# Eight tables looked up and two gathered, instead of ten looked up, in the first chunk of a DLRM tower

## The chip, the cores and the metric

The kernel runs on one core of a Trainium2 chip. A core has engines that run side by side: TensorE (PE, matmuls and transposes; its weight loads are the rows PEld), VectorE (DVE), ScalarE (ACT), GpSimd (POOL) and the sync engine (SP), and 16 DMA engines that move data between HBM and the on-chip SBUF. Matmuls write to PSUM banks, which ACT and DVE empty. The metric is the device time of one launch in microseconds (us), lower is better.

## The reference

2048 samples. For each, 27 embedding rows of 128 floats are fetched by id from 27 tables, all pairwise dot products of the 27 rows are taken (351 of them), 16 dense features are appended, and a three-layer network follows (367 to 512 to 256 to 1). Everything is float32.

```python
e = jnp.stack([tbl_0[ids[:, 0]], ..., tbl_26[ids[:, 26]]], axis=1)   # (2048, 27, 128)
dot_products = jnp.einsum('bnd,bmd->bnm', e, e)
z = dot_products[:, c, r]                                            # the pairs below the diagonal
h = jnp.concatenate([z, dense_ctx], axis=1)
h = jnp.maximum(h @ W_top1 + b_top1, 0.0)
h = jnp.maximum(h @ W_top2 + b_top2, 0.0)
y = h @ W_top3
```

## The kernel before

The batch is cut into 8 chunks of 256 samples, a chunk into two halves of 128. A chunk needs its 27 features as columns in `emb[p]` (p is the chunk's parity), feature-major on 128 partitions. They come in two ways.

- **Gathered tables** (17, among them all large ones). For each half and table, POOL issues one indirect DMA (L445) that fetches 128 rows of 512 B by the ids in `index[p]` into a slice of `rows[g]`. There are five such buffers, g = 0 to 4, of 4, 4, 3, 3 and 3 tables, so a chunk has ten groups k = 0 to 9 (k = 0 to 4 for the first half, 5 to 9 for the second) and 34 indirect DMAs. I write (c, k) for group k of chunk c. Before it refills a buffer, POOL waits until PE has transposed the group that lay in it, five groups earlier (L441). PE transposes a group into `gather_ps` (L475), once its rows have landed, and ACT copies the result to `emb` (L598).
- **Looked up tables** (10, all of 1000 rows). The whole table lies in SBUF as 125 partitions of 8 rows, split in a high and a low part (`table_hi` by ACT, L690; `table_lo` by DVE, L742). DVE compares the ids with row numbers, which gives one-hot matrices (L735), and PE multiplies table and one-hot matrix (L490), 8 rows times two parts, 16 matmuls per table. A unit is 2 rows: two one-hot instructions of DVE and four matmuls; a table has 4 units, a chunk 40. A ring of 4 one-hot buffers links DVE and PE. ACT copies the result to `emb` (L604). The ids come broadcast over the partitions, in 5 parts of 2 tables, `ids_all[part]` (SP, L319).

The pair products of a chunk are 16 "grams" (banks of 8 matmuls, L507; four groups of columns in each), copied out by ACT and DVE (L280), stored to a DRAM scratch by SP with small pieces (L293, four DMAs a half) and loaded back in the shape of layer 1's input (L301). The layers (L524, L536, L544) follow two chunks later.

**Order.** Each engine's queue is fixed by a list of events that every engine walks in the same way. `first_order()` is chunk 0's 40 units with the gathers (0, 0) to (0, 4) mixed in. `half_order(c, 1)` is the gathers (c, 5) to (c, 9), the grams of the first half of chunk c and the first 24 units of chunk c + 1; `half_order(c + 1, 0)` the gathers (c + 1, 0) to (c + 1, 4), the grams of the second half of c, the last 16 units of c + 1 and the layers of chunk c - 1. From chunk 1's second half on, this is a loop of two chunks, and `last_order()` ends it.

**Start.** SP loads the tables one after another through a ring of 4 stages in `emb[1]`: table k waits until the stage of table k - 4 has been split by ACT and DVE (L379). DVE's queue is, for each table, `table_low(k)` and the 8 one-hot instructions of the table's units (L783); then it is four units ahead of PE. POOL's queue is a loop of two chunks from the start (L456): 34 indirect DMAs of chunk 0, then those of chunk 1, and so on. SP sends, for the chunk after next, the ids and the index list (L314, L319) once PE has transposed the group (c, 9) of the chunk before it, and right behind them in its queue the stores of the grams (L293).

Of the kernel before, what the change touches and what calls it, by code (L numbers as in the profile page):

```python
# [63 lines left out]
N_UNITS = N_LOOKUP * UNITS_PER_TABLE  # L64
UNIT_RING = 4
# [51 lines left out]

def first_order():

    return merged(spread([("unit", 0, u) for u in range(N_UNITS)]), spread(gathers_of(0, 0), 0.05, 0.75))  # L120

# [24 lines left out]
def dlrm_tower(nc, dense_t, ids, lookup_ids, tables, w1, b1, w2, b2, w3, y_out):  # L146
# [6 lines left out]
    with ExitStack() as ctx:  # L153
# [48 lines left out]

        usual = tower(z[:, :, :], h1_rest[:, :, :], h2_first[:, :])
# [20 lines left out]
        gather_out = semaphore("gather_out")  # L224
        ids_ready = [semaphore(f"ids_ready{part}") for part in range(ID_PARTS)]
# [83 lines left out]
        def _(sp):  # L309
# [17 lines left out]
            def prefetch_ids(c, part):  # L327

                sp.wait_ge(unit_ready, (c - 1) * N_UNITS + (part + 1) * UNITS_PER_PART)
                settle(sp)  # L330
                load_ids(c, part)
# [45 lines left out]
            for k in range(STAGES, N_LOOKUP):  # L377

                sp.wait_ge(table_hi_ready, k - STAGES + 1)  # L379
                sp.wait_ge(table_lo_ready, k - STAGES + 1)  # L380
                load_table(k)
                if k - 1 < ID_PARTS:
                    load_ids(0, k - 1)
            for part in range(ID_PARTS):
                prefetch_ids(1, part)
# [40 lines left out]
            for part in range(LATE_PART):  # L426
                sp.wait_ge(ids_ready[part], (N_CHUNKS + 1) * 16)
# [4 lines left out]
        def _(pool):  # L432
            def gathers(c, p, use):
# [22 lines left out]
            with pool.Fori(0, N_CHUNKS // 2) as i:  # L456
                gathers(i * 2, 0, i)
                gathers(i * 2 + 1, 1, i)

        @block.tensor  # L460
        def _(pe):
# [17 lines left out]
            def lookup_unit(c, u):  # L479
# [6 lines left out]
                pe.wait_ge(unit_ready, c * N_UNITS + u + 1)  # L486
# [7 lines left out]
                last.then_inc(unit_free, 1)  # L494

# [70 lines left out]
            for what, c, k in first_order():  # L566
                if what == "gather":
                    gather(c, k)
                else:
                    if c == 0 and k % UNITS_PER_TABLE == 0:  # L570
# [13 lines left out]
        def _(act):  # L584
# [15 lines left out]
            def copy_lookup(c, p, k):  # L600

                act.wait_ge(unit_free, c * N_UNITS + (k + 1) * UNITS_PER_TABLE + UNIT_RING)
# [98 lines left out]
            for what, c, k in first_order():  # L701
                table, part = divmod(k, UNITS_PER_TABLE)
                if what == "gather":
                    copy_gather(c, c, k)
                elif part == UNITS_PER_TABLE - 1:
# [15 lines left out]
        def _(dve):  # L721
            dve.sem_inc(gram_out_dve, GRAM_FREE)

            def make_unit(c, u):

                k, part = divmod(u, UNITS_PER_TABLE)
                if u % UNITS_PER_PART == 0:

                    dve.wait_ge(ids_ready[u // UNITS_PER_PART], (c + 1) * 16)

                dve.wait_ge(unit_free, c * N_UNITS + u + 1)
# [43 lines left out]
            for k in range(N_LOOKUP):  # L775
# [8 lines left out]
                for u in range(k * UNITS_PER_TABLE, (k + 1) * UNITS_PER_TABLE):  # L784
                    make_unit(0, u)
# [60 lines left out]
```

## Time and profile before

| | us |
|---|---|
| median of 3 runs (lowest, highest) | 400.56 (400.27, 402.21) |
| the profiled execution's own time | 402.34 |
| its span, first to last instruction | 400.5 |
| PE busy | 366.1 (91%) |
| POOL busy | 269.4 (67%), of which L445 268.6 in 272 indirect DMAs, and 79.5 between them as "issue" |
| DVE busy | 255.7 (64%) |
| ACT busy | 147.3 (37%) |

The profile is one execution. What is outside of its span (402.34 against 400.5) stays as it is. "Issue" is idle time of an engine for which the profile shows no one it waited for. The chain that ended last is 75% PE, and POOL and its gathers are in it for a few per cent, at two places: around 104 us and from 335 us on. Busy shares say little here, since the start (table loads), the long middle part and the tail have different limits.

### The profile page before, as it was taken

What the parts mean: (1) busy time and instruction counts of PE and PEld (TensorE: products, weight loads), DVE (VectorE), ACT (ScalarE), POOL (GpSimd) and SP (SyncE); (2) the same over time, 40 slices, a digit from 0 to 9 for tenths busy, and PEclk for the clock granted to TensorE, in tenths of its full rate; (3) what the DMA queues carried; (4) which work ended last, traced back from release to release, by engine and by line L of the source; (5) the groups of instructions that cost most, each with busy time, mean ns of one, the idle gap of its engine ahead of it and who ended that gap; (6) DMA issues with size and microseconds to landing.
All of it is one profiled execution on the core that took longest, in us unless ns stands there. A gap on an engine that the chain in (4) does not pass through costs nothing.

```text
span 400.5 us, 9199 instructions
## 1 busy us (share of the span) xinstructions
PE 366.1 (91%) x3024; PEld 348.8 (87%) x3024; DVE 255.7 (64%) x751; ACT 147.3 (37%) x318; POOL 269.4 (67%) x279
## 2 busy tenths in 40 slices
PE   0767699999989999999999999999999999988587
PEld 0756599999989999989998999999998999887555
DVE  3789988798862787458763886378754887232010
ACT  2435333333333434333433335243434334343123
POOL 5777657777777777777777777777777777770000
PEclk9999999999999999999999999999999999998889
DMA  7999531853455327542555227532654246432300
GB/s 180 240 246 227 160 107 50 193 112 100 133 120 110 92 54 171 120 101 60 143 113 109 84 64 178 120 88 52 165 109 98 77 104 146 85 92 45 58 17 0
DMA packets 69932, 45.29 MB, mean 113 GB/s; under 512 B 54854, under 2 KB 58310, under 8 KB 69911
## 3 DMA queue, kind: packets, MB, share of 16 engines
q1 hardware_dynamic: 59577, 26.86, 28.9%
q0 software_dynamic: 8704, 17.84, 18.4%
q10 hardware_dynamic: 1630, 0.31, 0.5%
q8 instruction: 12, 0.20, 0.2%
q14 instruction: 9, 0.07, 0.1%
HBM read 39.02 MB, written 5.98 MB: 112 GB/s over the span
## 4 chain that ended last, share of the span: by engine, by line
PE 75%; DMA 9%; POOL 4%; DVE 4%; issue 3%; ACT 2%; SPq 1%; ACTq 1%; POOLq 0%
PE lookup_ps L490 32%; PE gram_ps L507 22%; PE layer_ps L524 7%; PE layer_ps L536 7%; PE gather_ps L475 6%; POOL rows L445 4%; DMA emb<-tbl 3%; DMA emb<-w 2%; DVE one_hot L735 2%; DMA rows<-tbl,index 2%; PE layer_ps L544 2%; DVE table_lo L742 1%; DMA gram_dram<-gram 1%; SPq L371 1%; SPq L325 1%
## 5 line engine op out<-in xcount | busy, mean ns | idle before, releaser
L445 POOL DMA_INDIRECT rows<-tbl,index x272 | 268.6, 987 | 89.7 <-issue 79.5
L735 DVE TENSOR_SCALAR one_hot<-ids_all,row_number 125x256 fp32r<-125x256 int32 x648 | 201.6, 370 | 81.7 <-PE lookup_ps L490 79.4
L490 PE MATMUL lookup_ps<-one_hot,table_hi 125*128 125x256 f32 x640 | 178.5, 309 | 20.3 <-DVE one_hot L735 20.3
L490 PE MATMUL lookup_ps<-one_hot,table_lo 125*128 125x256 f32 x640 | 161.5, 282 | 0.0
L490 PEld LDWEIGHTS lookup_ps<-one_hot,table_hi 125*128 125x128 f32 x640 | 122.7, 192 | 26.3 <-issue 21.9
L490 PEld LDWEIGHTS lookup_ps<-one_hot,table_lo 125*128 125x128 f32 x640 | 122.8, 192 | 0.2
L507 PE MATMUL gram_ps<-emb 128*108 128x108 f32 x1024 | 118.4, 261 | 1.4 <-issue 0.8
L507 PEld LDWEIGHTS gram_ps<-emb 128*108 128x108 f32 x1024 | 110.6, 177 | 2.2 <-issue 1.0
L598 ACT ACTIVATE emb<-gather_ps 128x384 f32<-128x384 f32 (+1 forms) x80 | 42.8, 534 | 41.2 <-PE gather_ps L475 34.1
L604 ACT ACTIVATE emb<-lookup_ps 128x256 f32<-128x256 f32 x80 | 30.7, 384 | 63.6 <-PE lookup_ps L490 63.6
L280 ACT COPY gram<-gram_ps 108x432 f32<-108x432 f32 x64 | 33.3, 520 | 55.1 <-PE gram_ps L507 52.9
L280 DVE COPY gram<-gram_ps 108x432 f32<-108x432 f32 x64 | 38.5, 602 | 18.1 <-PE gram_ps L507 16.1
L475 PE MATMUL gather_ps<-identity,rows 128*128 128x128 f32 x272 | 43.3, 275 | 4.2 <-DMA rows<-tbl,index 3.8
L475 PEld LDWEIGHTS gather_ps<-identity,rows 128*128 128x128 f32 x272 | 31.9, 142 | 5.2 <-DMA rows<-tbl,index 4.5
L524 PE MATMUL layer_ps<-z_hi,w_hi 128*128 128x256 f32 (+2 forms) x96 | 27.4, 285 | 1.9 <-DVE z_lo L749 1.9
L524 PE MATMUL layer_ps<-z_lo,w_hi 128*128 128x256 f32 (+2 forms) x96 | 27.1, 283 | 0.0
L524 PE MATMUL layer_ps<-z_hi,w_lo 128*128 128x256 f32 (+2 forms) x96 | 27.1, 282 | 0.0
L536 PE MATMUL layer_ps<-z,w_sb 128*128 128x256 f32 x84 | 22.3, 405 | 4.4 <-ACT z L636 4.4
L536 PEld LDWEIGHTS layer_ps<-z,w_sb 128*128 128x128 f32 x84 | 16.7, 205 | 7.0 <-ACT z L636 4.6
L636 ACT ACTIVATE z<-layer_ps,b_sb 128x256 f32<-128x256 f32 x21 | 9.1, 473 | 34.6 <-PE layer_ps L524 26.3
L524 PEld LDWEIGHTS layer_ps<-z_hi,w_hi 128*128 128x128 f32 (+2 forms) x96 | 18.3, 191 | 2.4 <-issue 2.4
L524 PEld LDWEIGHTS layer_ps<-z_lo,w_hi 128*128 128x128 f32 (+2 forms) x96 | 18.4, 192 | 0.0
(36 smaller groups left out, 115.9 us busy)
## 6 DMA issues: line engine op xcount, KB each, us to landing
ids_all<-lookup_ids SPq DMA_DIRECT2D x44, 256.0 KB
gram_dram<-gram SPq DMA_DIRECT2D x62, 91.1 KB
emb<-tbl SPq DMA_DIRECT2D x10, 448.0 KB
rows<-tbl,index POOLq DMA_INDIRECT x272
z<-gram_dram SPq DMA_DIRECT2D x14, 117.0 KB
z<-gram_dram SPq DMA_DIRECT2D x7, 104.0 KB
emb<-w SPq DMA_DIRECT2D x3, 192.0 KB
emb<-tbl SPq DMA_DIRECT2D x10, 52.0 KB
```

Of the source, the lines that this page charges most:

```text
L280: copy(gram[h][:, :, :, t:t + T_PER_BANK], src).then_inc(done, 1)
L445: pool.indirect_dma_start(rows[g][:, j * DIM:(j + 1) * DIM], None, tables[f], bass.IndirectOffsetOnAxis(index[p][:, h, f:f + 1], 0)).then_ ...
L475: last = nc.tensor.transpose(gather_ps[k % GATHER_BANKS][:, j * P:(j + 1) * P], rows[g][:, j * DIM:(j + 1) * DIM], identity[:, :])
L490: last = nc.tensor.matmul(lookup_ps[k % LOOKUP_BANKS], table[:, k, row, :], one_hot[u % UNIT_RING][:, r, :], start=(row == 0 and table is ...
L507: last = nc.tensor.matmul(gram_ps[b % 2][0:COLS, t * COLS:(t + 1) * COLS], group, group, start=True, stop=True)
L524: last = nc.tensor.matmul(layer_ps[bank][:, j * CHUNK:(j + 1) * CHUNK], w_half[0:K_ROWS[k], k, o * P:(o + 1) * P], z_half[0:K_ROWS[k], k, ...
L536: last = nc.tensor.matmul(layer_ps[o][:, 0:CHUNK], w2_sb[:, k, o * P:(o + 1) * P], to.h1[k], start=(k == 0), stop=(k == o1_tiles - 1))
L544: last = nc.tensor.matmul(layer_ps[0][0:1, 0:CHUNK], w3_sb[:, k:k + 1], to.h2[k], start=(k == 0), stop=(k == o2_tiles - 1))
L598: nc.scalar.activation(dst, src, ACT.Copy).then_inc(gather_out, 1)
L604: nc.scalar.activation(emb[p][:, :, len(GATHER) + k, :], src, ACT.Copy).then_inc(lookup_out, 1)
L636: last = nc.scalar.activation(to.h1[o], layer_ps[bank][:, j * CHUNK:(j + 1) * CHUNK], ACT.Relu, bias=b1_sb[:, o:o + 1])
L735: last = nc.vector.tensor_scalar(one_hot[u % UNIT_RING][:, r, :], table_ids, row_number[0:LOOKUP_PARTS, row:row + 1], None, ALU.is_equal)
```

## The change

In chunk 0, two of the ten tables (`EXTRA`, the last two of the order, features 25 and 26) are gathered instead of looked up. `FIRST_LOOKUP` is 8, `HALVES` is 2.

- **POOL** issues four more indirect DMAs, two tables for each half, between the groups (0, 4) and (0, 5). Their rows go to `h1_rest` and `h2_first`, which the layers first write in chunk 2's part of the order. POOL's loop now begins at chunk 2, chunks 0 and 1 are written out.
- **PE** leaves out 8 units of chunk 0 (32 matmuls) and does four transposes instead, after the units of the eight tables, into the banks of the lookups. The wait for the last two tables' split stands now ahead of `half_order(1, 0)`.
- **DVE** leaves out the 16 one-hot instructions of these units. It still splits all ten tables, since the later chunks look all of them up. **ACT** does two copies of 256 columns where it did two copies of 256 columns for the two tables.
- **SP** doesn't load part 4 of chunk 0's ids, and loads part 4 of chunk 1's ids at once after the tables. Its order otherwise stays.
- The gathers (0, 0) to (0, 4) are spread over 0.05 to 0.85 of the shorter first part.

```diff
+FIRST_LOOKUP = N_LOOKUP - HALVES
+EXTRA = list(range(FEATURES - HALVES, FEATURES))
+FIRST_UNITS = FIRST_LOOKUP * UNITS_PER_TABLE
...
 def first_order():
-    return merged(spread([("unit", 0, u) for u in range(N_UNITS)]), spread(gathers_of(0, 0), 0.05, 0.75))
+    order = merged(spread([("unit", 0, u) for u in range(FIRST_UNITS)]), spread(gathers_of(0, 0), 0.05, 0.85))
+    return order + [("extra", 0, h) for h in range(HALVES)]
...
+        extra_rows = [h1_rest[:, 0, :], h2_first[:, :]]
...
-                if k - 1 < ID_PARTS:
+                if (k - 1) * TABLES_PER_PART < FIRST_LOOKUP:
                     load_ids(0, k - 1)
-            for part in range(ID_PARTS):
+            for part in range(FIRST_LOOKUP // TABLES_PER_PART, ID_PARTS):
+                load_ids(1, part)
+            for part in range(FIRST_LOOKUP // TABLES_PER_PART):
                 prefetch_ids(1, part)
...
+            def gather_extra(h):
+                for j, n in enumerate(EXTRA):
+                    pool.indirect_dma_start(
+                        extra_rows[h][:, j * DIM:(j + 1) * DIM], None, tables[ORDER[n]],
+                        bass.IndirectOffsetOnAxis(index[0][:, h, ORDER[n]:ORDER[n] + 1], 0)).then_inc(extra_in[h], 16)
...
                 for k in range(N_GATHERS):
                     h, g = divmod(k, len(SLOTS))
+                    if k == len(SLOTS):
+                        for extra in extras:
+                            gather_extra(extra)
...
-            with pool.Fori(0, N_CHUNKS // 2) as i:
-                gathers(i * 2, 0, i)
-                gathers(i * 2 + 1, 1, i)
+            gathers(0, 0, 0, range(HALVES))
+            gathers(1, 1, 0)
+            with pool.Fori(0, N_CHUNKS // 2 - 1) as i:
+                gathers(i * 2 + 2, 0, i + 1)
+                gathers(i * 2 + 3, 1, i + 1)
...
+            def extra(h):
+                pe.wait_ge(extra_in[h], 16 * len(EXTRA))
+                pe.wait_ge(lookup_out, FIRST_LOOKUP + h + 1)
+                for j in range(len(EXTRA)):
+                    last = nc.tensor.transpose(lookup_ps[h][:, j * P:(j + 1) * P],
+                                               extra_rows[h][:, j * DIM:(j + 1) * DIM], identity[:, :])
+                last.then_inc(extra_done, 1)
...
-            run(0, 0, first_steps)
+            run(0, 0, half_order(0, 1))
+            pe.wait_ge(table_hi_ready, N_LOOKUP)
+            pe.wait_ge(table_lo_ready, N_LOOKUP)
+            run(0, 0, half_order(1, 0))
...
+            def copy_extra(h):
+                act.wait_ge(extra_done, h + 1)
+                dst = emb[0][:, h * HALF_LANE:(h + 1) * HALF_LANE, EXTRA[0]:EXTRA[-1] + 1, :]
+                src = lookup_ps[h].rearrange("d (f t s) -> d f t s", f=len(EXTRA), s=GROUP)
+                nc.scalar.activation(dst.rearrange("d t f s -> d f t s"), src, ACT.Copy).then_inc(lookup_out, 1)
...
                 table_low(k)
-                for u in range(k * UNITS_PER_TABLE, (k + 1) * UNITS_PER_TABLE):
-                    make_unit(0, u)
+                if k < FIRST_LOOKUP:
+                    for u in range(k * UNITS_PER_TABLE, (k + 1) * UNITS_PER_TABLE):
+                        make_unit(0, u)
```

**POOL's queue from its start**, before (the row of DMAs is group (0, 0); a group and a REGISTER_ALU alternate from there on):

```order
L454 AFFINE_SELECT identity<-identity 128x128
L456 UNCONDITIONAL_BRANCH
L456 ISA
L441 ISA
L445 DMA rows<-tbl,index 128x128 x4
L441 REGISTER_ALU
```

and now, up to the first group of chunk 2 (`h_rest` and `h_first` are the two buffers of the layers):

```order
L486 AFFINE_SELECT identity<-identity 128x128
L477 DMA rows<-tbl,index 128x128 x17
L458 DMA h_rest<-tbl,index 128x128 x2
L458 DMA h_first<-tbl,index 128x128 x2
L477 DMA rows<-tbl,index 128x128 x51
L490 UNCONDITIONAL_BRANCH
L490 ISA
L473 ISA
L477 DMA rows<-tbl,index 128x128 x4
```

Four DMAs stand ahead of the 51 that end chunks 0 and 1, and the jump into the loop stands behind them instead of at the start.

**DVE's queue at the last tables** (tables 7, 8 and 9), before:

```order
L742 TENSOR_TENSOR table_lo<-emb,table_hi 125x1024
L735 TENSOR_SCALAR one_hot<-ids_all,row_number 125x256 x8
L742 TENSOR_TENSOR table_lo<-emb,table_hi 125x1024
L735 TENSOR_SCALAR one_hot<-ids_all,row_number 125x256 x8
L742 TENSOR_TENSOR table_lo<-emb,table_hi 125x1024
L735 TENSOR_SCALAR one_hot<-ids_all,row_number 125x256 x28
L280 COPY gram<-gram_ps 108x108x4
```

and now:

```order
L801 TENSOR_TENSOR table_lo<-emb,table_hi 125x1024
L794 TENSOR_SCALAR one_hot<-ids_all,row_number 125x256 x8
L801 TENSOR_TENSOR table_lo<-emb,table_hi 125x1024 x2
L794 TENSOR_SCALAR one_hot<-ids_all,row_number 125x256 x20
L300 COPY gram<-gram_ps 108x108x4
```

Tables 8 and 9 are split back to back, and the first one-hot of chunk 1 stands 16 one-hots earlier.

## Rows read from the trace of the kernel before

**Rows 1.** Busy time by stretch: PE, PEld, DVE, ACT, POOL, granted clock, DMA share, GB/s.
```profile
40.00:50.00 10.00, 6.92 (x44) 5.82 (x44) 10.00 (x28) 3.15 (x5) 6.62 (x7) 1.00 0.59 161
160.00:200.00 40.00, 40.00 (x344) 38.71 (x343) 26.44 (x83) 15.19 (x35) 30.41 (x31) 1.00 0.44 106
```

**Rows 2.** DVE in order of time: start, us, instruction, count, idle before and releaser.
```profile
42.58 1.27 DVE L742 TENSOR_TENSOR table_lo<-emb,table_hi 125x1024 fp32r<-125x1024 f32 x1
43.77 2.64 DVE L735 TENSOR_SCALAR one_hot<-ids_all,row_number 125x256 fp32r<-125x256 int32 x8
46.33 1.27 DVE L742 TENSOR_TENSOR table_lo<-emb,table_hi 125x1024 fp32r<-125x1024 f32 x1
47.52 6.11 DVE L735 TENSOR_SCALAR one_hot<-ids_all,row_number 125x256 fp32r<-125x256 int32 x22
```

**Rows 3.** Chain that ended last, in order of time: start, us, engine and line.
```profile
52.34 0.44 PE gather_ps L475 x4
...
87.22 0.44 PE gather_ps L475 x4
...
91.58 0.44 PE gather_ps L475 x4
...
99.69 0.33 PE gather_ps L475 x3
...
106.82 5.04 DMA rows<-tbl,index
...
207.31 4.32 PE layer_ps L524 x36
...
251.20 4.32 PE layer_ps L524 x36
...
358.94 2.78 DMA rows<-tbl,index
```

**Rows 4.** POOL in order of time, one indirect DMA each.
```profile
47.59 0.94 POOL L445 DMA_INDIRECT rows<-tbl,index  x1 [0.30 <-issue]
53.58 0.95 POOL L445 DMA_INDIRECT rows<-tbl,index  x1 [5.04 <-PE gather_ps L475]
56.08 1.75 POOL L445 DMA_INDIRECT rows<-tbl,index  x1 [0.30 <-issue]
...
79.85 0.95 POOL L445 DMA_INDIRECT rows<-tbl,index  x1 [0.30 <-issue]
...
84.97 0.95 POOL L445 DMA_INDIRECT rows<-tbl,index  x1 [0.30 <-issue]
...
93.03 0.94 POOL L445 DMA_INDIRECT rows<-tbl,index  x1 [0.30 <-issue]
...
98.05 0.95 POOL L445 DMA_INDIRECT rows<-tbl,index  x1 [0.30 <-issue]
...
101.82 0.95 POOL L445 DMA_INDIRECT rows<-tbl,index  x1 [0.30 <-issue]
...
106.82 0.95 POOL L445 DMA_INDIRECT rows<-tbl,index  x1 [0.30 <-issue]
...
141.19 0.97 POOL L445 DMA_INDIRECT rows<-tbl,index  x1 [0.30 <-issue]
```

**Rows 5.** PE in order of time, the transposes of groups (2, 0) and (2, 1).
```profile
106.75 0.60 PE L475 MATMUL gather_ps<-identity,rows 128*128 128x128 f32 x4
...
111.90 0.66 PE L475 MATMUL gather_ps<-identity,rows 128*128 128x128 f32 x4 [1.58 <-DMA rows<-tbl,index]
```

**Rows 6.** The sync engine's DMA issues in order of time.
```profile
105.26 1.69 SPq L319 DMA_DIRECT2D ids_all<-lookup_ids  x3
107.17 5.14 SPq L293 DMA_DIRECT2D gram_dram<-gram  x4
```

**Rows 7.** Busy time by stretch, columns as in rows 1.
```profile
108.00:112.00 4.00, 2.42 (x24) 2.21 (x23) 2.56 (x8) 1.22 (x3) 3.01 (x4) 1.00 0.86 232
...
364.00:368.00 4.00, 4.00 (x27) 4.00 (x27) 0.78 (x2) 1.02 (x2) 0.00 (x0) 0.58 0.21 24
```

More of the change, by code:

```diff
@@ L115, in layers_of, with units_before, ids_loads @@
     return [(layer, c, None) for layer in LAYERS]
+def units_before(c):
+    if isinstance(c, int) and c == 0:
+        return 0
+    return c * N_UNITS - (N_UNITS - FIRST_UNITS)
+def ids_loads(c, part):
+    return c + 1 if part * UNITS_PER_PART < FIRST_UNITS else c
 def first_order():
-    return merged(spread([("unit", 0, u) for u in range(N_UNITS)]), spread(gathers_of(0, 0), 0.05, 0.75))
+    order = merged(spread([("unit", 0, u) for u in range(FIRST_UNITS)]), spread(gathers_of(0, 0), 0.05, 0.85))
+    return order + [("extra", 0, h) for h in range(HALVES)]
 def half_order(c, h):
@@ L224, in dlrm_tower @@
         gather_out = semaphore("gather_out")
+        extra_in = [semaphore(f"extra_in{h}") for h in range(HALVES)]
+        extra_done = semaphore("extra_done")
         ids_ready = [semaphore(f"ids_ready{part}") for part in range(ID_PARTS)]
@@ L327, in prefetch_ids @@
             def prefetch_ids(c, part):
-                sp.wait_ge(unit_ready, (c - 1) * N_UNITS + (part + 1) * UNITS_PER_PART)
+                sp.wait_ge(unit_ready, units_before(c - 1) + (part + 1) * UNITS_PER_PART)
                 settle(sp)
@@ L426, in _ @@
             for part in range(LATE_PART):
-                sp.wait_ge(ids_ready[part], (N_CHUNKS + 1) * 16)
+                sp.wait_ge(ids_ready[part], ids_loads(N_CHUNKS, part) * 16)
             sp.wait_ge(index_ready[N_CHUNKS % 2], (N_CHUNKS // 2 + 1) * 16)
@@ L432, in _, with gathers @@
         def _(pool):
-            def gathers(c, p, use):
+            def gather_extra(h):
[3 more added lines that the diff above has]
+                        bass.IndirectOffsetOnAxis(index[0][:, h, ORDER[n]:ORDER[n] + 1], 0)).then_inc(extra_in[h], 16)
+            def gathers(c, p, use, extras=()):
                 pool.wait_ge(index_ready[p], (use + 1) * 16)
@@ L484, in lookup_unit @@
                     pe.wait_ge(lookup_out, c * N_LOOKUP + k + 1)
-                pe.wait_ge(unit_ready, c * N_UNITS + u + 1)
+                pe.wait_ge(unit_ready, units_before(c) + u + 1)
                 for r in range(UNIT_ROWS):
@@ L568, in _ @@
                     gather(c, k)
+                elif what == "extra":
+                    extra(k)
                 else:
-                    if c == 0 and k % UNITS_PER_TABLE == 0:
+                    if k % UNITS_PER_TABLE == 0:
                         pe.wait_ge(table_hi_ready, k // UNITS_PER_TABLE + 1)
@@ L600, in copy_lookup @@
             def copy_lookup(c, p, k):
-                act.wait_ge(unit_free, c * N_UNITS + (k + 1) * UNITS_PER_TABLE + UNIT_RING)
+                act.wait_ge(unit_free, units_before(c) + (k + 1) * UNITS_PER_TABLE + UNIT_RING)
                 src = lookup_ps[k % LOOKUP_BANKS].rearrange("d (t s) -> d t s", s=GROUP)
                 nc.scalar.activation(emb[p][:, :, len(GATHER) + k, :], src, ACT.Copy).then_inc(lookup_out, 1)
+            def copy_extra(h):
[3 more added lines that the diff above has]
+                nc.scalar.activation(dst.rearrange("d t f s -> d f t s"), src, ACT.Copy).then_inc(lookup_out, 1)
             def split_high(c, k, to, ready, reads):
@@ L704, in _ @@
                     copy_gather(c, c, k)
+                elif what == "extra":
+                    copy_extra(k)
                 elif part == UNITS_PER_TABLE - 1:
@@ L727, in make_unit @@
                 if u % UNITS_PER_PART == 0:
-                    dve.wait_ge(ids_ready[u // UNITS_PER_PART], (c + 1) * 16)
-                dve.wait_ge(unit_free, c * N_UNITS + u + 1)
+                    dve.wait_ge(ids_ready[u // UNITS_PER_PART], ids_loads(c, u // UNITS_PER_PART) * 16)
+                dve.wait_ge(unit_free, units_before(c) + u + 1)
                 table_ids = ids_all[u // UNITS_PER_PART][0:LOOKUP_PARTS, k % TABLES_PER_PART, :]
```

## The prediction, written before the changed kernel was run

> **What bounds the kernel now.** I read busy time by stretch first. From 40 to 50 us DVE is busy all of the time and PE 6.92 of 10; in the long middle part PE is busy 40.00 of 40 at a granted clock of 1.00 [rows 1]. So the start hangs on DVE (which itself follows the table loads until about 35 us), the middle on PE: one chunk lasts 251.20 - 207.31 = 43.89 us from layer 1 to layer 1 [rows 3]. The view of POOL in order of time then shows a second engine that is as full as PE, though its busy share is 67%: its indirect DMAs start 0.95 + 0.30 = 1.25 us after each other with no larger gap from 53.58 us until the last one at 358.94. 34 of them take at least 42.5 us of a 43.89 us chunk. The one hole is 5.04 us before group (1, 0) at 53.58, where POOL has finished chunk 0 at 47.59 + 0.94 = 48.53 and waits until PE has transposed (0, 5) [rows 4].
>
> The question is then where PE and POOL meet. In the chain, PE hands over to POOL and to a gather that lands after 5.04 us, at 106.82 us [rows 3]: PE arrived at group (2, 1) at 111.90 - 1.58 = 110.3 us and waited 1.58 us for its rows [rows 5]. Until there PE had been faster than POOL, since the first two chunks carry no layers. After it PE stands still for nothing until the last groups. **So whatever PE wins in chunk 0 comes to (2, 1) as a longer wait, unless the rows of (2, 1) land earlier.** That is the point on which I build the sum.
>
> **PE and DVE in chunk 0.** Removed are 16 one-hots of DVE: two times 8 after the last two splits, 46.33 - 43.77 = 2.56 us for eight of them [rows 2]. DVE splits table 8 from 42.58 and would split table 9 right behind, 2 x 1.19 us (43.77 - 42.58), and would begin chunk 1's one-hots at 45.0. Three units of 0.64 us (2.56 / 4) come before (0, 5) in PE's order, so the third is ready at 46.9. Before, chunk 1's one-hots began after eight at 6.11 / 22 = 0.278 us, at 49.7, and the third unit was ready at 51.4; PE was at (0, 5) at 52.34, 0.9 us later [rows 2, 3]. Now 47.8. **PE is 4.6 us earlier at (0, 5)**, not 5.1: while POOL rested the one-hots took 0.278 us instead of 0.32, and POOL no longer rests. PE's own 32 matmuls lie beside DVE's work and cost nothing. The added waits of PE (rows of the extra groups, a free lookup bank, copies of the first grams' last columns) have everything of the next half queued behind them, and cost nothing as I see it: the extra DMAs are issued 20 us earlier, and ACT's two copies end before DVE has the third unit. The other two waits (splits of tables 8 and 9) end at 45.0, long before PE comes to `half_order(1, 0)`. SP's ids for chunk 1 have one load more ahead of them and one less long before; part 0 of them must land by 45.0, which I take as just met; each tenth that it is late comes off the 4.6.
>
> **POOL in chunk 0.** Four more indirect DMAs at 1.25 = 5.0 us go in front of (0, 5). All later groups of the chunk move by that, and chunk 0 ends at 53.5. PE is then long past (0, 5), so no wait is left, and (1, 0) starts at 53.8 instead of 53.58: **POOL is 0.25 us later** from here. The hole of 5.04 us is what hides the four; with any price above 1.26 us each it comes through. Bounds for one: 1.25, and 1.75 + 0.30 = 2.05, the longest row (56.08, beside a run of one-hots) [rows 4]. I take the former, because almost all rows are there, and because up to 42 us POOL's times and its neighbours on DVE don't change, only what it fetches.
>
> A rule of the Trainium skill speaks against a price of 1.25 ("SBUF — State Buffer", section "SBUF: two separate sides"): VectorE and GpSimd share a pair of SBUF ports under an exclusive lock, and the one that comes second "fully blocks", so that GpSimd's descriptors aren't written meanwhile. The trace agrees so far as some rows are longer beside DVE's work, by 0.8 us at most. What it would give at its worst is a rival of its own below.
>
> **The walk to (2, 1).** I take for each group the start of its last DMA plus 0.25 us, plus 2.8 us until PE can go on, as at the very end (358.94 and 2.78) [rows 3], and compare with PE.
> (1, 5): 79.85 + 3.05 = 82.9; PE 87.22 - 4.6 = 82.6. It waits, 4.3 early. (1, 6): 84.97 + 3.05 = 88.0; PE 91.58 - 4.3 = 87.3. It waits, 3.6 early. (1, 8): 93.03 + 3.05 = 96.1; PE 99.69 - 3.6 = 96.1, just in time ((1, 7) and (1, 9) have a little more room). (2, 0): 101.82 + 3.05 = 104.9; PE 106.75 - 3.6 = 103.2. It waits, 1.9 early. (2, 1): PE arrives at 110.3 - 1.9 = 108.4. The rows come at 106.82 + 0.25 + 2.8 = 109.9 if nothing is in the way, and at 106.82 + 0.25 + 5.04 = 112.1 if they take as long as before [rows 3 to 5].
> Why 5.04 before? SP's three loads of ids (256 KB each) at 105.26 and the gram stores in small pieces from 107.17 for 5.14 us lay over this group [rows 6]. Both follow PE's transposes of (1, 9), and so come about 3.6 us earlier: the ids leave the group, the stores cover it from 103.6 to 108.7. I know no row for stores without ids, and take the middle between the ends, 111.0. PE goes on **0.9 us earlier** than at 111.90 (range -0.2 to +2.0).
>
> **To the end.** From there PE is dense and the same, so it stays 0.9 early if rows never fail it, and POOL must bring its last group 0.9 us earlier instead of 0.25 later, because the tail begins with these rows. It can: it took 141.19 - 98.05 = 43.1 us for chunk 2, less than PE's 43.89 [rows 4, 3], and only later settled at PE's step without one visible wait, through slightly longer DMAs. I take that POOL's excess depends on where it stands to DVE's work and that it falls in step with PE again. Sum: 402.34 - 0.9 = 401.4 for the profiled execution (span 399.6); the profiled one lay 1.8 above the median of the runs, so **399.7 us** against 400.56, a gain of 0.2%. A measurement of this kernel can tell about 0.5% (2.0 us) from no change, so this is "the same". Of 4.6 us won in the first chunk 3.7 end in waits for rows.
>
> **Rivals.**
> *POOL paces the end (0.2).* PE's gain at (2, 1) is real, but POOL doesn't catch up: its last rows come 0.25 late, and the kernel takes 400.8. For it: POOL has no gap at all. Against it: the 43.1 us above.
> *The extra DMAs, or the first entry to POOL's loop, cost more than the hole holds (0.15). Slower.* The place is POOL's queue before (2, 1): four at up to 2.05 us are 3.2 us more, and the jump into code that hasn't run now stands right ahead of (2, 0), where POOL has nothing to spare. From 0.9 us more the kernel is slower than before, from 2.9 us more by over 0.5%. At 3.2: 399.7 + 3.2 = 402.9. Half of it, 401.3, is likelier.
> *Each extra DMA stands still for a whole split of DVE (0.02). Slower.* 1.27 us each [rows 2], 4 x 1.27 = 5.1 us more on POOL: 399.7 + 5.1 = 404.8. No row of POOL shows so long a stop, 0.8 us over the usual is the most. That is the lock of the page named above, at its worst.
> *The clock (0.1).* PE now waits about 2.6 us at (2, 1) instead of 1.58. Then it was busy 2.42 of 4 us and the clock stayed at 1.00 (2.4 GHz); at 364 to 368 us, after the last waits for rows, the granted clock was 0.58, most of the stretch at 1.2 GHz [rows 7]. Such a stretch behind (2, 1) would cost 4 x (1 - 0.58) = 1.7 us of PE: 401.4.
> *More comes through (0.12). Faster.* The rows of (2, 1) land after 2.8 us (2.0 early) and POOL's overlong DMAs before it vanish: 42 from 53.58 to 106.82 + 0.95 took 54.2 us instead of 42 x 1.25 = 52.5, another 1.7. Together 3.7: 396.9. Half of it, 398.7, is as likely.
> *PE was never held by POOL (0.03).* Then all 4.6 come through: 396.0. The wait of 1.58 us speaks against it.
> *The forecast's own case* has 0.38: 398.6 to 400.8, by the two ends at (2, 1).
>
> **Chances and range.** Faster than 398.56: half of the faster rival, all of the last, and a little of the forecast's own case, 0.13. Slower than 402.56: a third of the POOL rival, all of the one behind it, the clock together with a bad landing, 0.09. The rest, 0.78, is within 0.5%. The range that leaves out 2 in 10: 398.3 to 402.2.
>
> **What the profile after would show.** Right: POOL's hole before (1, 0) gone and its start near 53.8; (0, 5) on PE near 47.8; PE waiting for rows at (1, 5), (1, 6), (2, 0), and more than 2 us at (2, 1), which starts near 111.0; a chunk still 43.9 us; the last DMA of POOL near 358.0. Wrong: (1, 0) starting after 54.5; one of the four, or the one after the loop's entry, with a gap or over 1.5 us; one-hots waiting for ids at 45 us; a granted clock under 1 before 360 us; or (2, 1) with no wait at all, which would mean that POOL isn't what holds PE there.

## The result: 3.3% slower, and the profile after

| | before | changed |
|---|---|---|
| median of 10 runs each, us | 400.96 | 413.85 |
| lowest, highest | 399.53, 403.56 | 412.47, 417.44 |
| own time of the profiled execution, its span | 402.34, 400.5 | 414.69, 412.9 |

The ratio is 1.0328 (95% interval 1.0292 to 1.0363). The prediction had 399.7 us, with a range up to 402.2: it missed by 14 us, and on the other side. The two spans differ by 12.4 us, and the question is where these lie.

**The start is close to the forecast up to 55 us, and then the gain is gone.** POOL in order of time, in the changed kernel (columns as in [rows 4]; L458 are the extra DMAs, L477 the usual ones):

```profile
27.09 1.65 POOL L458 DMA_INDIRECT h_rest<-tbl,index  x1 [0.30 <-PE gather_ps L509]
...
31.54 1.26 POOL L458 DMA_INDIRECT h_first<-tbl,index  x1 [0.30 <-PE gather_ps L509]
...
43.12 1.96 POOL L477 DMA_INDIRECT rows<-tbl,index  x1 [0.30 <-issue]
...
55.38 0.94 POOL L477 DMA_INDIRECT rows<-tbl,index  x1 [0.30 <-issue]
```

The hole of 5.04 us before (1, 0) [rows 4] is gone. The four extra DMAs and their pauses of 0.3 us take 31.54 + 1.26 + 0.30 - 27.09 = 6.0 us instead of 5.0, another one takes 1.96, and (1, 0) starts at 55.38 instead of 53.8 as forecast. The longer ones all start while DVE splits a table:

```profile
26.69 1.23 DVE L801 TENSOR_TENSOR table_lo<-emb,table_hi 125x1024 fp32r<-125x1024 f32 x1 [0.79 <-ACT table_hi L747]
...
30.75 1.23 DVE L801 TENSOR_TENSOR table_lo<-emb,table_hi 125x1024 fp32r<-125x1024 f32 x1 [0.40 <-ACT table_hi L747]
...
41.85 2.40 DVE L801 TENSOR_TENSOR table_lo<-emb,table_hi 125x1024 fp32r<-125x1024 f32 x2
```

At 27.09, 31.54 and 43.12 the splits have 0.83, 0.44 and 1.13 us to go, and the DMAs take 0.70, 0.31 and 1.01 us more than the usual 0.95. The last of them is the change's own doing, since it puts two splits back to back. This is read from the rows; no run moved a split alone.

The chain of the changed kernel on the way to (2, 1) (start, us, what; see [rows 3]):

```profile
47.26 0.85 PE gather_ps L509 x4
...
101.58 0.91 POOL rows L477
102.84 4.06 DMA rows<-tbl,index
```

PE is at (0, 5) at 47.26 (before 52.34, forecast 47.8). At 106.94 it starts (2, 0), after a wait for its data. PE in order of time from there, columns as in [rows 5]:

```profile
106.94 0.69 PE L509 MATMUL gather_ps<-identity,rows 128*128 128x128 f32 x4 [1.85 <-DMA rows<-tbl,index]
...
111.98 0.60 PE L509 MATMUL gather_ps<-identity,rows 128*128 128x128 f32 x4
```

(2, 1) starts at 111.98, before at 111.90 [rows 5]: of 5 us won nothing is left. Busy time by stretch, changed kernel, columns as in [rows 1]:

```profile
40.00:50.00 10.00, 8.33 (x50) 7.56 (x51) 8.47 (x22) 3.12 (x6) 7.87 (x8) 0.83 0.69 198
108.00:112.00 4.00, 4.00 (x28) 4.00 (x27) 2.05 (x5) 0.96 (x3) 3.08 (x4) 0.64 0.84 168
160.00:200.00 40.00, 35.40 (x272) 33.91 (x271) 20.75 (x65) 12.19 (x28) 30.55 (x32) 0.91 0.36 85
183.00:188.00 5.00, 4.70 (x23) 4.70 (x24) 4.12 (x13) 0.00 (x0) 3.78 (x5) 0.50 0.19 52
183.00:190.00 7.00, 6.70 (x37) 6.70 (x37) 5.24 (x16) 0.94 (x2) 5.24 (x6) 0.55 0.18 49
277.00:283.00 6.00, 4.77 (x29) 4.77 (x30) 4.67 (x16) 0.31 (x1) 1.42 (x2) 0.72 0.12 30
```

In the first row DVE has 1.5 of 10 us free, where it had none, and PE's granted clock is 0.83, where it was 1.00 [rows 1]. From 108 to 112 us PE is busy all the time at a granted clock of 0.64, partly at 1.2 GHz, right behind the wait. It needs 5.04 us from (2, 0) to (2, 1), where before it needed 110.3 - 106.75 = 3.55.

**The 12 us come later, in two pieces.** Layer 1 in the chain of the changed kernel, for chunks 0 to 5:

```profile
119.62 4.32 PE layer_ps L568 x36
...
163.70 4.33 PE layer_ps L568 x36
...
215.18 4.32 PE layer_ps L568 x36
...
259.00 4.32 PE layer_ps L568 x36
...
308.86 4.32 PE layer_ps L568 x36
...
352.75 4.32 PE layer_ps L568 x36
```

The steps are 44.08, 51.48, 43.82, 49.86 and 43.89 us; before, they were 43.83 to 43.89, as the one in [rows 3]. Two of the steps are 7.6 and 6.0 us too long. In the first of them the chain goes through this:

```profile
175.75 0.03 issue
175.78 0.06 DVEq L850
175.84 0.12 issue
175.96 0.34 DVE one_hot L794
176.30 2.39 issue
178.69 0.09 DVEq L850
178.78 3.86 issue
182.63 0.13 DVE one_hot L794
```

L850 is the loop statement of DVE's queue. The end of its body is reached, DVE stands for 2.39 us, runs one register instruction of L850, and stands for another 3.86, with nobody that it waits for. DVE in order of time says the same:

```profile
175.69 0.61 DVE L794 TENSOR_SCALAR one_hot<-ids_all,row_number 125x256 fp32r<-125x256 int32 x2 [1.04 <-PE lookup_ps L524]
182.63 3.62 DVE L794 TENSOR_SCALAR one_hot<-ids_all,row_number 125x256 fp32r<-125x256 int32 x12 [6.33 <-issue]
...
270.98 0.62 DVE L794 TENSOR_SCALAR one_hot<-ids_all,row_number 125x256 fp32r<-125x256 int32 x2 [1.05 <-PE lookup_ps L524]
277.56 3.40 DVE L794 TENSOR_SCALAR one_hot<-ids_all,row_number 125x256 fp32r<-125x256 int32 x12 [5.96 <-issue]
```

and so does PE:

```profile
183.30 0.58 PE L524 MATMUL lookup_ps<-one_hot,table_hi 125*128 125x256 f32 x1 [4.60 <-DVE one_hot L794]
...
278.23 0.58 PE L524 MATMUL lookup_ps<-one_hot,table_hi 125*128 125x256 f32 x1 [4.18 <-DVE one_hot L794]
```

PE, which is four units behind DVE, uses them up and then stands for 4.60 and 4.18 us. Behind the first wait the granted clock is 0.50, all at 1.2 GHz, from 183 to 188 us, and 0.55 from 183 to 190 (above), which costs 7 x 0.45 = 3.2 us more: 4.6 + 3.2 = 7.8, near the 7.6 of the first piece. Around the second it is 0.72 from 277 to 283 us: 4.18 + 6 x 0.28 = 5.9, of 6.0. The kernel before has neither: its stretch from 160 to 200 us is 40.00 busy at 1.00 [rows 1], now 35.40 at 0.91, and DVE, at the same place of its queue, goes on without a stop:

```profile
175.41 2.33 DVE L735 TENSOR_SCALAR one_hot<-ids_all,row_number 125x256 fp32r<-125x256 int32 x8 [1.05 <-PE lookup_ps L490]
```

What could such a stop be? The page's part on DMA queues has one line for the queue that brings DVE's code, first before, then changed (packets, MB, share):

```profile
q14 instruction: 9, 0.07, 0.1%
```

```profile
q14 instruction: 20, 0.16, 0.1%
```

The packets are 8 KB each (0.16 MB / 20). That queue serves more than DVE, so the count alone doesn't say whose code it was. Their times say more. This is the same part of the page for the stretch from 170 to 190 us of the changed kernel:

```profile
q14 instruction: 3, 0.02, 0.3%
```

In the kernel before, this stretch has no such packet. From 170 to 268 us there are 5 and from 268 to 365 us another 5, one set for each jump back, where the kernel before has none from 162 to 361 us.

### The profile page after: what moved, and what is told of

Same layout as the page of the kernel before. It is cut to its first block, busy times and chain, and to the rows that moved or that the text cites. A ratio compares the mean times of both kernels' runs of the same rounds, so it can differ in the third digit from the quotient of the medians.

```text
span 412.9 us, 9101 instructions
## 1 busy us (share of the span) xinstructions
PE 370.0 (90%) x2996; PEld 351.9 (85%) x2996; DVE 253.2 (61%) x735; ACT 147.3 (36%) x318; POOL 274.8 (67%) x283
## 4 chain that ended last, share of the span: by engine, by line
PE 77%; DMA 9%; issue 5%; DVE 4%; ACT 2%; POOL 2%; ACTq 1%; SPq 1%; DVEq 0%; POOLq 0%
PE lookup_ps L524 30%; PE gram_ps L551 23%; PE layer_ps L568 7%; PE layer_ps L580 7%; PE gather_ps L509 7%; DMA emb<-tbl 6%; DVE one_hot L794 2%; PE layer_ps L588 2%; DMA rows<-tbl,index 2%; DVE table_lo L801 2%; POOL rows L477 2%; DMA gram_dram<-gram 1%; ACT table_hi L747 1%; SPq L345 0%; ACT z_hi L669 0%
## 5 line engine op out<-in xcount | busy, mean ns | idle before, releaser
L477 POOL DMA_INDIRECT rows<-tbl,index x272 | 269.2, 990 | 90.5 <-issue 79.1
L794 DVE TENSOR_SCALAR one_hot<-ids_all,row_number 125x256 fp32r<-125x256 int32 x632 | 199.0, 373 | 99.1 <-PE lookup_ps L524 77.8
L551 PE MATMUL gram_ps<-emb 128*108 128x108 f32 x1024 | 120.1, 263 | 1.6 <-issue 0.8
L551 PEld LDWEIGHTS gram_ps<-emb 128*108 128x108 f32 x1024 | 112.5, 179 | 2.4 <-ACT emb L648 1.0
L300 ACT COPY gram<-gram_ps 108x432 f32<-108x432 f32 x64 | 33.3, 520 | 54.7 <-PE gram_ps L551 54.2
L509 PE MATMUL gather_ps<-identity,rows 128*128 128x128 f32 x272 | 44.5, 280 | 9.0 <-DMA rows<-tbl,index 8.3
```

The costliest lines, as they stand in the source:

```text
L300: copy(gram[h][:, :, :, t:t + T_PER_BANK], src).then_inc(done, 1)
L477: pool.indirect_dma_start(rows[g][:, j * DIM:(j + 1) * DIM], None, tables[f], bass.IndirectOffsetOnAxis(index[p][:, h, f:f + 1], 0)).then_ ...
L509: last = nc.tensor.transpose(gather_ps[k % GATHER_BANKS][:, j * P:(j + 1) * P], rows[g][:, j * DIM:(j + 1) * DIM], identity[:, :])
L551: last = nc.tensor.matmul(gram_ps[b % 2][0:COLS, t * COLS:(t + 1) * COLS], group, group, start=True, stop=True)
L794: last = nc.vector.tensor_scalar(one_hot[u % UNIT_RING][:, r, :], table_ids, row_number[0:LOOKUP_PARTS, row:row + 1], None, ALU.is_equal)
```

## The experiments

**The theory (A in the expectations):** DVE's loop lies at another place of its code, since 17 instructions ahead of it are gone, and at that place the jump back finds its target no longer on the chip and waits for code. **Rivals:** something that the change adds holds DVE or changes its pace (the extra gathers, two tables split back to back, a part of the ids loaded at another time); or the code of another engine (ScalarE's, POOL's) moved. A second question (P) is what is left of the gain in chunk 0 once the stops are gone, and whether POOL's pace takes it.

The position is counted in DVE's instructions as the trace shows them, those that execute ahead of the first one of the loop. It was 206 before and is 189 in the changed kernel; the body has 291 and 292. An error of this count that all kernels share would move every position alike and not their distances. Most experiments move the loop by idle increments of an unused semaphore, which cost DVE no work (n of them move it by n - 1):

```diff
+        dve_pad = semaphore("dve_pad")
...
+            for _ in range(20):
+                dve.sem_inc(dve_pad, 1)
```

### Moving the loop in the changed kernel

> The changed kernel with 20 semaphore increments that nobody waits for put into VectorE's queue at the start, where it waits for the first table anyway. They move VectorE's loop back to about the place in its code that it had before the change; no work is changed. Theory A (place of the code): the 6.3 and 6.0 us in which VectorE stood at its loop's back edge go, the extra instruction transfers at that time go, and the time is about 400.5 (399.5 to 401.5), as the changed kernel was before 160 us no slower than the old one. Theory B (the two stalls are waits for data or semaphores that the new order made late): nothing changes, 413 to 414. Theory C (the loop body is one instruction longer, 292 instead of 291, and that is what no longer fits): 413 to 414 too.

402.48 us, ratio 1.0026 (0.9997 to 1.0056), span 399.7. The median is 1 us above the range expected, as the kernel before is above its usual one in these runs (401.96). 12 us are gone with 20 instructions that do nothing. DVE at its jump:

```profile
175.55 2.33 DVE L795 TENSOR_SCALAR one_hot<-ids_all,row_number 125x256 fp32r<-125x256 int32 x8 [1.06 <-PE lookup_ps L525]
```

There is no stop, and q14 has 10 packets. All that the change adds is still there, so the rival that blames it is out for these 12 us.

> The changed kernel with 8 idle semaphore increments instead of 20. Theory A: the outcome is one of the two levels, about 400.5 or about 413, and tells on which side of 8 instructions the boundary lies; nothing in between. If the stall grew or shrank with the number of instructions, the time would be near 408.

A single run: 401.37 us, span 399.6, no stop. Position 196 is enough.

> The changed kernel with 2 idle semaphore increments in VectorE's queue (one is merged by the build, so its code before the loop is 190 instructions instead of 189). In the changed kernel's trace the loop's first instruction starts 2.9 us after the jump back and the second 3.9 us after the first, as if the first were the last in a block of code of 8192 bytes (128 instructions, the size of the instruction transfers). Theory A (place, with blocks of 128): one instruction more puts the loop's first instruction at the head of the next block, both stalls go, 400 to 402.5. Theory D (the stall has to do with how much code of VectorE there is, and eases by degrees): 411 to 414, little changed by one instruction.

403.39 us, ratio 1.0062 (1.0031 to 1.0094), span 401.6. The loop begins at 190 instead of 189, **one instruction later, and both stops are gone**, here at the first jump:

```profile
177.48 2.33 DVE L795 TENSOR_SCALAR one_hot<-ids_all,row_number 125x256 fp32r<-125x256 int32 x8 [1.06 <-PE lookup_ps L525]
```

Its time is 0.9 us above the range expected, and its span 1.9 us above that with 20: PE is at (2, 1) at 112.27 there and at 110.46 with 20.

### The same position without the change

This one leaves out 16 of chunk 0's one-hots in the kernel before, so the looked-up values of four tables are wrong there, and puts the loop at 190, next to the changed kernel's 189, which I took for the same place:

```diff
-                for r in range(UNIT_ROWS):
+                for r in range(1 if skip else 0, UNIT_ROWS):
...
-                    make_unit(0, u)
+                    make_unit(0, u, k in (1, 2, 3, 4))
```

> The kernel before, with 16 of VectorE's 80 one-hot instructions in chunk 0 left out (the first of each unit of tables 1 to 4), so the output of these tables is wrong; POOL, PE and SP keep their order. VectorE's code before its loop is 16 instructions shorter, nearly as in the changed kernel (190 against 189), and its loop body keeps its 291 instructions. Theory A (place): two stalls of about 6 us at VectorE's back edges and 411 to 414. Theory B (late data of the new order) and theory C (length of the body): no stall, 398 to 401.

401.43 us, ratio 0.9986 (0.9955 to 1.0016), span 401.6, q14 at 9: **no stop, theory A missed in this form.** The loop begins at 190 here and at 189 in the changed kernel. If code comes in blocks, a block could just begin at 190. A packet of 8 KB would hold 128 instructions if each has 64 bytes, which is a guess here and is tested below with 129 increments. So the theory became: blocks of 128 instructions with an edge at 190 (62, 190, 318, 446, ...). The one-instruction run above was made to test it. At 189 the loop covers four blocks and its first instruction is the last of one; at 190 it covers three.

> The kernel before with 17 idle semaphore increments in VectorE's queue at the start: a control of what the padding itself costs, with the loop a little further on in the code and, by theory A, not yet at the next boundary. All theories: 400.5 to 401.5, no stall at the back edges.

402.61 us, ratio 1.0014 (0.9979 to 1.0049), span 399.8: the idle instructions themselves cost nothing that these runs can tell, at position 222. (The time is above the range expected, again with 401.96 for the kernel before.)

The next leaves out 36 one-hots (all tables but the first, one of the two in each unit), for position 170: four blocks, but with 20 instructions of the first block still ahead.

```diff
-                    make_unit(0, u)
+                    make_unit(0, u, k > 0)
```

> The kernel before with 36 one-hots left out (the first of each unit of tables 1 to 9 in chunk 0, so these tables' output is wrong): 170 instructions before the loop, 291 in it. Theory A (the loop touches four blocks of 128 instead of three, which it does for 155 to 189 before it): a stall after each of the two jumps back, at least the 2.9 us of the first block, and 403 to 412. Theory E (only a loop whose very first instruction ends a block stalls): no stall, 398 to 402.

398.3 us, ratio 0.9931 (0.9903 to 0.996), span 396.1, so the time missed what was expected. The stop is there, but once per jump and not twice, q14 has 19 packets, and the chain shows it:

```profile
170.56 2.52 issue
173.09 0.09 DVEq L790
173.17 0.05 issue
173.22 0.10 DVE one_hot L735
```

What I hadn't counted is that fewer one-hots bring chunk 0 forward: POOL starts (1, 0) at 49.4 and PE is at (2, 1) at 105.5, 6.4 us earlier than before. Of these 3.0 are left at (7, 0), 324.92 against 327.92. A wait of 0.75 us for rows at 150.26, before the first jump, took some 0.9 of the other 3.4. Layer 1 is in the chain at 157.94, 203.25, 247.07 and 292.08, so the steps over the two jumps are 45.31 and 45.01 instead of 43.89: two jumps with one stop each cost this kernel 1.4 + 1.1 = 2.5 us, a fifth of what the changed kernel pays for two jumps with two stops each.

### Is it this edge, and nothing else of the change?

> The changed kernel with 129 idle increments in VectorE's queue (128 more instructions than in the changed kernel, 317 before the loop instead of 189): the loop's first instruction again ends a block of 128, one block further on. Theory A: both stalls are back, 2.9 and 3.9 us at each of two jumps, the transfers of instructions on the queue go from 10 to about 20 again, and the time is 12 to 13 us over the kernels with 2 to 20 such instructions: 412 to 416, of which up to 2 us may be the start made later by the increments themselves. Rival (fewer instructions of VectorE before the loop are worse, whatever the place): 400 to 404.

412.62 us, ratio 1.0288 (1.0253 to 1.0323), q14 at 21. Position 317 is 189 + 128, again the last of a block, and the stops are back, 20 instructions having taken them away and 129 having brought them back:

```profile
180.52 3.62 DVE L795 TENSOR_SCALAR one_hot<-ids_all,row_number 125x256 fp32r<-125x256 int32 x12 [6.30 <-issue]
```

The cleanest test is the kernel before with 112 such instructions (206 + 111 = 317), which has nothing of the change:

> The kernel before the change with 112 idle increments of a semaphore put ahead of VectorE's work, nothing else: 317 instructions then stand ahead of VectorE's loop, as in the run of the changed kernel with 129 of them. Theory (code blocks; the place of the loop decides, the change itself is innocent): two stalls of some 6 us at VectorE's jump back, near 176 and 271 us, q14 with some 19 to 21 transfers, and 412 to 416 us, 11 to 15 us over the kernel before. Rival (it needs something else of the change, the extra gathers or ScalarE's and POOL's new code, besides the place): no stall, q14 at 9 or 10, and 400 to 403 us; a delay of VectorE's start by some microseconds can raise that to 406.

415.45 us, ratio 1.0337 (1.0291 to 1.0383), span 413.2, q14 at 20. **The kernel before loses as much as the change lost, by idle instructions alone:**

```profile
176.83 0.65 DVE L736 TENSOR_SCALAR one_hot<-ids_all,row_number 125x256 fp32r<-125x256 int32 x2 [1.07 <-PE lookup_ps L491]
183.70 3.78 DVE L736 TENSOR_SCALAR one_hot<-ids_all,row_number 125x256 fp32r<-125x256 int32 x12 [6.22 <-issue]
```

> The changed kernel with 20 idle semaphore increments at the start of ScalarE's queue instead of VectorE's: a control for whether moving anything a little at the start is what helped. Theory A (VectorE's own code): the stalls stay, 411 to 416. Rival (any small shift in time or of another engine's code helps): about 401.

The same 20 increments on ScalarE instead: 411.59 us (a single run), span 409.8, q14 at 20, stops of DVE stay (5.10 us as "issue" at 181.32). It is the place of DVE's own code that decides, not that of ScalarE's.

### What the change is worth without the stops

The extra gathers left out, with the padding of 20 kept; PE transposes a constant instead, so two features of chunk 0 are wrong:

```diff
-            gathers(0, 0, 0, range(HALVES))
+            gathers(0, 0, 0)
...
-                pe.wait_ge(extra_in[h], 16 * len(EXTRA))
```

> The changed kernel with 20 increments (no stall), without its four extra indirect DMAs: PE transposes a constant in place of their rows, so the output of the two tables is wrong; everything else stays. Theory P (POOL holds PE at (2, 1), and the four DMAs are what takes the gain): POOL has no wait for (0, 5) and starts chunk 1 near 48.8 instead of 54.7 us, PE passes (2, 1) about 5 us earlier, and the time is 395 to 397. Rival (something else in chunk 0 or later holds PE, such as the ids or the landing of the rows): 399 to 401, as with the four DMAs.

397.65 us, ratio 0.9899 (0.987 to 0.9928), a little above what was expected. The ratio is 1.3% under that with the DMAs (1.0026), while the two profiled spans differ by 399.7 - 397.6 = 2.1 us only. POOL starts (1, 0) at 50.6 instead of 54.7, and PE is at (2, 1) at 107.81 instead of 110.46. (Expected were 48.8, and about 5 us instead of these 2.7.) So the four DMAs weren't free: they filled POOL's hole and more, and their price stands at (2, 1).

Half of the change, one table gathered with two extra DMAs and nine looked up (position 198; SP's loads of the ids for chunk 1 are in the old order again):

```diff
-FIRST_LOOKUP = N_LOOKUP - HALVES
-EXTRA = list(range(FEATURES - HALVES, FEATURES))
+FIRST_LOOKUP = N_LOOKUP - 1
+EXTRA = FEATURES - 1
```

> One table is gathered in chunk 0 instead of two (two extra indirect DMAs, nine tables looked up); 198 instructions of VectorE before its loop, so no stall at the back edges by theory A. POOL has finished chunk 0 and both extras at 48.5 + 2.5 + 0.3 = 51.3 us, and PE transposes group (0, 5) about 2.5 us earlier than before, at 49.8, which lets POOL go on at 51.0. So the two meet, the first DMA of chunk 1 starts 2.2 us earlier than before instead of 1 to 2 us later, and if POOL is what holds PE at (2, 1), the kernel gains up to 2.2 us: 398.5 to 399.5 where before has 400.6. If POOL doesn't hold PE, it gains half of what two tables gain, and two tables gained nothing: 400 to 401.

399.86 us, ratio 0.9963 (0.9937 to 0.9988), span 397.9. The medians differ by 1.2 us, where up to 2.2 were expected. It is **the fastest of the kernels that compute everything**, 0.1 to 0.6% ahead of before. POOL starts (1, 0) at 51.8, 1.8 us earlier than before. PE's wait for the rows of (2, 1), in this kernel and then in the changed kernel with 20 idle instructions:

```profile
108.26 0.92 PE L507 MATMUL gather_ps<-identity,rows 128*128 128x128 f32 x4 [2.08 <-DMA rows<-tbl,index]
```

```profile
110.46 0.66 PE L510 MATMUL gather_ps<-identity,rows 128*128 128x128 f32 x4 [2.16 <-DMA rows<-tbl,index]
```

Before, the wait was 1.58 and the clock stayed [rows 5, 7]. Here it is over 2 us, and the stretch from 110 to 116 us in the kernel with 20 idle instructions, against the one without the extra gathers, shows a lower clock:

```profile
110.00:116.00 6.00, 5.54 (x38) 5.54 (x39) 2.04 (x6) 1.43 (x3) 4.48 (x6) 0.72 0.56 118
```

```profile
110.00:116.00 6.00, 6.00 (x59) 6.00 (x58) 4.66 (x14) 2.49 (x6) 4.70 (x5) 1.00 0.57 121
```

Granted 0.72 is 6 x 0.28 = 1.7 us of lost PE time. With the padding PE is 1.4 us earlier than before at (2, 1), and layer 1 of chunk 0 is at 119.73, before at 119.60: the clock has taken all of it. The kernel with one extra table starts (2, 1) 3.6 us early and keeps 2.1 of it, the one without the extra DMAs 4.1 and keeps 4.1, at a clock of 1.00.

**A longer wait doesn't always lower the clock.** In the kernel with ScalarE's increments PE waits as long, at (1, 5) and at (2, 0), and the clock stays:

```profile
84.17 0.44 PE L510 MATMUL gather_ps<-identity,rows 128*128 128x128 f32 x2 [2.16 <-DMA rows<-tbl,index]
107.05 0.44 PE L510 MATMUL gather_ps<-identity,rows 128*128 128x128 f32 x2 [2.43 <-DMA rows<-tbl,index]
```

```profile
84.00:90.00 6.00, 5.83 (x53) 5.69 (x54) 3.56 (x11) 2.44 (x5) 4.63 (x5) 1.00 0.54 141
107.00:113.00 6.00, 5.72 (x52) 5.51 (x53) 3.40 (x10) 2.41 (x5) 4.48 (x6) 1.00 0.82 185
```

The kernel with 8 increments waits 2.64 us at (2, 0) and is granted 1.00 from 107 to 113 us too. So of the six kernels with a wait of 1.85 us or more in chunks 1 and 2, four paid for it with the clock and two didn't. What decides between them no run shows.

The start of the changed kernel therefore comes out differently in each of its padded forms. Layer 1 of chunk 0 is in the chain at 117.73 us with 129 increments (no wait for rows, and no fall of the clock), at 118.60 with ScalarE's, at 118.88 with 8, at 119.62 in the changed kernel itself, at 119.73 with 20 and at 121.56 with 2. Before, it was at 119.60. From one profile each, what the change is worth at this point lies between 1.9 us won and 2.0 lost.

## Why the prediction was wrong, step by step

- **"From there PE is dense and the same, so it stays 0.9 early": wrong, and this is the step that cost 12 us.** It took for granted that nothing else changes in the long middle part. I had looked at jumps, but only at the one that the diff moves (POOL's first entry into its loop, where the next DMA starts 1.5 us after the one before, 0.3 more than usual), and not at what 17 missing instructions do to the place of DVE's loop. What the runs showed in its place: at this loop's two jumps back DVE stood for 6.33 and 5.96 us, PE for 4.60 and 4.18, and the two chunks took 7.6 and 6.0 us more than 43.89. The rival "slower" had 0.15 with 403 us at its upper end, for extra DMAs and POOL's jump; the mechanism that came true was in none of the rivals.
- **A rule on such jumps.** The Trainium skill ("Runtime: NRT & Kernel Launch", section "Instruction fetch mechanics") states that an engine holds only a small window of code that is refilled in blocks, and a taken branch whose target is outside of the window forces a fetch before execution goes on. The mechanism agrees with these runs. The block of 16 KiB or 256 instructions that the same section of the Trainium skill gives doesn't agree for DVE: here the packets are 8 KB, and 189 and 317, 128 apart, both stop while 190, 198, 208 and 222 don't. The measurement decides.
- **POOL in chunk 0: right mechanism, size too small.** Forecast (1, 0) at 53.8; it came at 55.4, and at 54.7 with the padding. The extra DMAs took 1.5 each in the changed kernel, the value that I took, 1.25, was the lower bound, and with 20 increments they did take 1.25. What I put at nothing is the DMA beside the two splits in a row: 1.96 us there, 1.97 with 20 increments, which with its pause of 0.30 is above my upper bound of 2.05. The rival in which each extra DMA stands still for a whole split of DVE (0.02) was priced at 5.1 us. A smaller form of it came true: two of the extra DMAs and the one beside the two splits were longer by about what the split had left, 0.70 + 0.31 + 1.01 = 2.0 us. I also read the row at 56.08 as lying beside one-hots; DVE starts a copy of the grams there, at 56.07.
- **PE in chunk 0: right in its places, less so in its sizes.** 47.3 against a forecast of 47.8 at (0, 5), and waits for rows at (1, 5), (1, 6) and (2, 0) as in the walk. But PE came to (1, 5) at 84.95 - 1.68 = 83.3 instead of 82.6, behind a granted clock of 0.57 from 46 to 50 us, its wait there was 1.68 instead of 0.3, and the longest wait was at (2, 0) and not at (2, 1), where there was none.
- **(2, 1) at 111.0, 0.9 early: wrong in size.** It came at 111.98, in the range given (-0.2 to +2.0). Two terms made it up: the rows of (2, 0), whose last DMA started 0.8 us later than forecast (102.84 against 102.07) and took 4.06 us instead of 2.8; and the clock behind that wait.
- **The clock rival (0.1) came true in the changed kernel, at (2, 0) instead of (2, 1).** It isn't a term that one can count on, since in two of the padded kernels the clock stayed behind waits as long. In the kernel with 20 idle instructions, where the code stops are gone, it takes the 1.4 us that PE is early at (2, 1). Its ratio is 1.0026 (0.9997 to 1.0056) where the forecast was a gain of 0.2%; both are "the same" by the bound of 0.5%. Its span is 399.7, the forecast's 399.6, but layer 1 of chunk 0 at 119.73 shows that this isn't the forecast's gain.
- **That POOL's lateness doesn't come through to the end: right in that kernel.** With the padding, (1, 0) is 1.15 us late and the last DMA of POOL starts at 359.07, before at 358.94.
- The two pieces are 7.6 + 6.0 = 13.6 us, and the spans differ by 12.4: the tail gives about 1 us back. Before, PE waited 1.15 us for the last rows, and the 64 matmuls of the last grams behind it took 8.34 us, with the clock of 0.58 [rows 7]. In the changed kernel PE doesn't wait for these rows, and the same matmuls take 6.98; some of this is lost again later in the tail.

## What to carry to other kernels

An edit that adds or removes instructions ahead of an engine's loop moves the loop in that engine's code, and this can cost more than the edit is worth: count the instructions ahead of each loop and the loop's length in every engine's queue, not only in the one that the diff is about. A change that loses time as "issue" right behind a loop statement is not to be judged before some idle instructions have been put ahead of that loop. And what is won ahead of a wait for data makes that wait longer, and the clock can make it cost PE a second time: it fell behind such waits in four of six kernels here, by 1.4 to 1.7 us of PE each time.

## What the runs showed of the hardware

- **DVE's code comes in blocks of 8 KB, here 128 instructions, and the place of a loop of some 290 instructions decides what its jump back costs.** The positions of the 13 kernels (the body has 289 to 292 instructions):

| first instruction of the loop | blocks covered | stops per jump | kernels |
|---|---|---|---|
| 170 | 4 | one, 2.3 to 2.5 us | before, 36 one-hots left out |
| 189 | 4, first instruction last of a block | two, 2.3 to 3.9 us each | changed, also with ScalarE's increments |
| 190, 196, 198, 206, 208, 222 | 3 | none | eight, the one before among them |
| 317 | 4, first instruction last of a block | two | changed and before, both with idle instructions |

- A second stop follows, by the chain, where only one instruction of the fetched block is left to run: the next block isn't there either. At 170, 20 instructions are left, and no second stop is seen. That this is because the next block is fetched meanwhile is argued, not shown. Why three blocks stay on the chip and four don't is not shown either. The packets fit a store of four blocks, one of them fetched ahead: a loop of four blocks brings in 5 packets from one jump to the next (170 to 268 us in the changed kernel, 170 to 259 us in the one with 36 one-hots left out), and the kernel before, with three, none.
- At the jumps of the other engines, at about the same time, the changed kernel shows no such stop: POOL's next DMA starts at 176.09, 0.30 us behind the one before, and ScalarE's idle times there end with PE's results. What a stop would cost on PE's own code is open.
- The granted clock was 0.50 (1.2 GHz) from 183 to 188 us behind a wait of PE of 4.60 us, 0.64 from 108 to 112 us and 0.72 from 110 to 116 in the stretches behind waits of 1.85 and 2.16 us, and 1.00 behind waits of 2.16, 2.43 and 2.64 us in two other kernels.
- An indirect DMA of POOL that starts while DVE splits a table takes longer by about what the split has left: 0.70, 0.31 and 1.01 us more with 0.83, 0.44 and 1.13 us left, and with 2 increments 0.97 more with 1.10 left (a DMA of 1.92 us at 26.66, a split of 1.23 us at 26.53). One that starts within 0.02 us of the first split of the pair isn't longer (0.95 us at 41.87, the split at 41.85).
